# How far the later steps of a tile lie behind its sums in the third gather layer

### What does this kernel compute?

```python
def _sage_layer(x, src, dst, inv_deg, W_self, W_neigh, b):
    agg = jax.ops.segment_sum(x[src], dst, num_segments=N_NODES)
    mean = agg * inv_deg[:, None]
    return x @ W_self + mean @ W_neigh + b
...
h = _sage_layer(h, src, dst, inv_deg, W2_self, W2_neigh, b2)   # third layer
x = x + h
h = relu(layernorm(x))
Qh = h @ Wq + bq;  Kh = h @ Wk + bk;  Vh = h @ Wv + bv         # then per head:
s = sum(Qh * Kh) / sqrt(32)
```

### What was edited?

In the third layer TensorE now does, for tile t: the sums over the first block; then turn_normed and project of tile t-1; then the sums over the other blocks; then turn and products of tile t in the same turn of the loop. VectorE does residual, norm_fold and project_vector of tile t-1 between the one-hots of the first block and those of the others. ScalarE does all of its steps for one tile in their order. What each step computes is the same.

```diff
@@ -677,12 +677,13 @@
 
             idle_ps = banks[:, 3 if l < 2 else 7, :]
 
-            def sums(t):
+            def sums(t, behind_first=None):
                 b0, b1 = span(pe, t)
 
                 wait(pe, W["mean_made"], since("mean_made", l, t))
                 pe.matmul(agg[:, 0:D + 1], zeros[:, 0:P], zeros[:, 0:D + 1], start=True, stop=False)
-                with pe.Fori(b0, b1 + 1) as b:
+
+                def of_block(b):
                     pe.wait_ge(W["rows_ready"], since("rows_ready", l, b + 1))
                     for j in range(BJ):
                         pe.wait_ge(W["onehot_made"], since("onehot_made", l, (b + t) * BJ + j + 1))
@@ -690,6 +691,15 @@
                                   start=False, stop=False).then_inc(W["onehot_used"], 1)
                     for _ in range(4 if l < 2 else 2):
                         pe.matmul(idle_ps, zeros[:, 0:P], zeros[:], start=True, stop=True)
+                if behind_first is None:
+                    with pe.Fori(b0, b1 + 1) as b:
+                        of_block(b)
+                else:
+                    of_block(b0)
+                    behind_first()
+                    with pe.If(b0 < b1):
+                        with pe.Fori(b0 + 1, b1 + 1) as b:
+                            of_block(b)
                 pe.matmul(agg[:, 0:D + 1], zeros[:, 0:P], zeros[:, 0:D + 1], start=False, stop=True).then_inc(W["agg_done"], 1)
 
             def turn(t):
@@ -718,20 +728,20 @@
                 products(t)
 
             def last_layer_step(t):
+                def tile_before():
+                    if there(t - 1):
+                        turn_normed_tensor(pe, t - 1)
+                        project_tensor(pe, t - 1)
                 if there(t):
-                    sums(t)
-                if there(t - 1):
-                    turn(t - 1)
-                if there(t - 4):
-                    turn_normed_tensor(pe, t - 4)
-                if there(t - 2):
-                    products(t - 2)
-                if there(t - 4):
-                    project_tensor(pe, t - 4)
+                    sums(t, behind_first=tile_before)
+                    turn(t)
+                    products(t)
+                else:
+                    tile_before()
             if l < 2:
                 first_and_rest(pe, NT, step)
             else:
-                pipeline(pe, NT, 4, last_layer_step)
+                pipeline(pe, NT, 1, last_layer_step)
 
         def sage_vector(dve, l):
             def means(t):
@@ -763,22 +773,20 @@
 
             def last_layer_step(t):
                 def between():
-                    if there(t - 4):
-                        norm_fold_vector(dve, t - 4)
-                    if there(t - 3):
-                        residual(t - 3)
+                    if there(t - 1):
+                        residual(t - 1)
+                        norm_fold_vector(dve, t - 1)
+                        project_vector(dve, t - 1)
                 if there(t):
 
                     onehots(dve, l, t, *base_and_span(dve, l, t), behind_first=between)
                     means(t)
                 else:
                     between()
-                if there(t - 5):
-                    project_vector(dve, t - 5)
             if l < 2:
                 first_and_rest(dve, NT, step)
             else:
-                pipeline(dve, NT, 5, last_layer_step)
+                pipeline(dve, NT, 1, last_layer_step)
 
         def sage_scalar(act, l):
             to = by_partition(tables[l + 1]) if l < 2 else x1_dram
@@ -816,21 +824,14 @@
                 act.activation(root, var_eps, ACT.Sqrt).then_inc(Q["sqrt"], 1)
 
             def last_layer_step(t):
-                if there(t - 6):
-                    values_out_scalar(act, t - 6)
-                if there(t - 1):
-                    own_rows(t - 1)
-                if there(t - 4):
-                    norm_scalar(act, t - 4)
-                if there(t - 3):
-                    store(t - 3)
-                    root_of(t - 3)
-                if there(t - 2):
-                    x_load(t - 2)
-                if there(t - 1):
-                    take_turned(t - 1)
-                if there(t - 4):
-                    take_normed_scalar(act, t - 4)
+                own_rows(t)
+                x_load(t)
+                take_turned(t)
+                store(t)
+                root_of(t)
+                norm_scalar(act, t)
+                take_normed_scalar(act, t)
+                values_out_scalar(act, t)
             if l < 2:
                 first_and_rest(act, GS, step)
                 store(0, GS)
@@ -841,7 +842,10 @@
                 step(NT - 1)
                 store(NT - 1)
             else:
-                pipeline(act, NT, 6, last_layer_step)
+                last_layer_step(0)
+                with act.Fori(1, NT - 1) as t:
+                    last_layer_step(t)
+                last_layer_step(NT - 1)
                 act.wait_ge(Q["hln_out"], 16 * NT)
```

### What did one profiled run look like?

One profiled execution on the slowest core, in us unless ns is written; L12 is line 12 of the kernel. 1 busy time (PEld: TensorE's weight loads), 2 busy tenths in 40 slices (PEclk: granted clock), 3 DMA queues, 4 the chain that ended last, 5 costly groups with the idle time before them and its releaser, 6 DMA issues. The chain is left out here.

```text
span 4525.6 us, 80362 instructions
## 1 busy us (share of the span) xinstructions
PE 3547.2 (78%) x15394; PEld 2485.9 (55%) x16105; DVE 2116.6 (47%) x6178; ACT 503.5 (11%) x1176; POOL 3117.9 (69%) x3154
## 2 busy tenths in 40 slices
PE   4888888887888888887888888882676776767687
PEld 2555556564565565554666666661454554545534
DVE  4333333334333333333454455552676767767733
ACT  2000000000000000000011011110111111111112
POOL 4777777776777777776777777765777777777100
PEclk9999999999999999998999999995787887888899
DMA  6333333334333333333444444446545545444311
GB/s 205 105 114 115 115 105 115 114 105 115 114 105 114 114 105 114 114 105 110 127 133 130 131 133 127 133 120 133 150 135 148 141 136 150 135 142 130 98 66 57
DMA packets 279473, 549.58 MB, mean 121 GB/s; under 512 B 103262, under 2 KB 172710, under 8 KB 275502
## 3 DMA queue, kind: packets, MB, share of 16 engines
q0 software_dynamic: 150528, 414.45, 32.7%
q10 hardware_dynamic: 65998, 75.34, 5.0%
q1 hardware_dynamic: 62848, 58.74, 4.3%
HBM read 490.73 MB, written 56.75 MB: 121 GB/s over the span
## 5 line engine op out<-in xcount | busy, mean ns | idle before, releaser
L582 POOL DMA_INDIRECT arena<-h_table,idx_v x2352 | 2238.7, 952 | 797.3 <-issue 714.3
L689 PE MATMUL banks<-arena 128*128 x5856 | 1464.2, 395 | 289.0 <-SPq L604 261.4
L689 PEld LDWEIGHTS banks<-arena 128*128 128x128 f32 x5856 | 1108.8, 195 | 610.7 <-issue 424.5
L641 DVE TENSOR_SCALAR arena<-iota_t,dst_e 128x128 f32<-128x128 f32 x2928 | 843.0, 306 | 851.7 <-PE banks L689 571.1
L1005 POOL DMA_INDIRECT arena<-vs_table,idx_v x784 | 875.8, 1117 | 286.9 <-issue 282.7
L1205 PE MATMUL banks<-arena 128*128 x1952 | 519.7, 418 | 86.7 <-DVE arena L1507 86.1
L692 PE MATMUL banks<-zeros 128*128 128x512 bf16 x1730 | 503.1, 386 | 39.7 <-issue 3.7
L1205 PEld LDWEIGHTS banks<-arena 128*128 128x128 f32 x1952 | 366.6, 199 | 236.3 <-issue 164.6
L692 PEld LDWEIGHTS banks<-zeros 128*128 128x128 bf16 x2440 | 242.8, 100 | 233.1 <-issue 16.0
L739 DVE TENSOR_SCALAR small<-banks 128x1 f32<-128x1 f32 x147 | 23.2, 158 | 732.2 <-PE banks L693 732.2
L793 ACT ACTIVATE lhs<-banks 128x512 f32<-128x512 f32 x147 | 87.8, 597 | 2356.3 <-PE banks L703 1652.2
(11 more groups left out here) (239 smaller groups left out, 2449.0 us busy)
## 6 DMA issues: line engine op xcount, KB each, us to landing
arena<-h_table,idx_v POOLq DMA_INDIRECT x2352
arena<-dst_dram SPq DMA_DIRECT2D x14, 1792.0 KB
arena<-vs_table,idx_v POOLq DMA_INDIRECT x784
h_table<-arena ACTq DMA_DIRECT2D x12, 1024.0 KB
tiles<-hln_dram ACTq DMA_DIRECT2D x64, 128.0 KB
hc_dram<-lhs ACTq DMA_DIRECT2D x64, 128.0 KB
tiles<-vs_table ACTq DMA_DIRECT2D x63, 128.0 KB
vs_table<-arena ACTq DMA_DIRECT2D x49, 132.0 KB
```

The costliest lines, as they stand in the source:

```text
L582: pool.indirect_dma_start(ring[:, s * BJ + j, 0:width], None, table, bass.IndirectOffsetOnAxis(idx_v[:, half, n * BJ + j:n * BJ + j + 1], ...
L641: dve.tensor_scalar(onehot[:, j, :], iota_t[:], dst_e[:, bass.ds(b * BJ + j, 1)], None, ALU.is_equal).then_inc(W["onehot_made"], 1)
L689: pe.matmul(agg[:, 0:D + 1], onehot[:, j, :], ring[:, (b % SLOTS) * BJ + j, 0:D + 1], start=False, stop=False).then_inc(W["onehot_used"], 1)
```

### How fast was the old version?

| What | Before |
| --- | --- |
| time, median of 3 | 4525.74 us |
| the profiled execution, its time / its span | 4527.4 us / 4525.6 us |
| TensorE busy | 3547.2 us (78%) |
| GpSimd busy | 3117.9 us (69%) |
| VectorE busy | 2116.6 us (47%) |
| ScalarE busy | 503.5 us (11%) |
| gathers of the three layers (L582) | 2352, 2238.7 us busy, 797.3 us idle before them, 714.3 us of it issue |
| last gather of the third layer starts at | 3039.0 us |

### Did it help?

The kernel now needs 4.5% more time.

The change makes the kernel slower: 4730.43 us (median of 8 runs, 4728.05 to 4735.13) against 4528.3 us (median of 8 runs), a ratio of 1.0448 with a 95% interval of 1.0437 to 1.0459, or 202 us.

A forecast was written before the change was run, and what follows sets the result against it. It took GpSimd's gathers (20.0 us a tile) as the limit before, and a chain across three engines (23.3 us) after. Chain 145 us, drain 15 us less and clock 25 us more gave 4680 us, range 4610 to 4790.

The forecast's parts named there:

- The chain: Third layer: one tile's steps in order across three engines make a tile 23.3 us against 20.3, 145 us over 48 tiles.
- first block after 4.1 us: Third layer: the next tile's first sums start 4.1 us after the end of the sums, the second layer's order.
- project after 8.5: Third layer, TensorE: residual through turn and copy let project start an estimated 8.5 us after the end of the sums.
- second block after 14.4: Third layer: project 2.9 us, project_vector 2.5 us, then the next one-hots; the second block starts at about 14.4 us.
- the whole tile 23.3: Third layer: after the second block's start, four blocks of 2.2 us and the end give 23.3 us.
- The clock: Third layer, TensorE: if the granted clock, 1.00, falls in part, its matmuls stretch, for which 25 us are added.
- TensorE's busy share of the layer: Third layer: TensorE is busy about 75% after the change, not 86%.
- The drain: After the third layer's last sums: shorter by an estimated 15 us, with one tile left in place of several.
- The ring of 7 slots: Third layer: the ring of gathered rows holds enough rows for the tile's blocks.
- The case for the other side: VectorE and ScalarE finish within the first block's sums, gathers stay the limit, only drain saved: 4510 us; faster by over 0.2%: 0.06.

### Why was the prediction right on the direction and the mechanism, and what it mis-sized?

The forecast was 4680 us (4610 to 4790), slower with a chance of 0.89; 4730 us came out. It held that the change removes no work but makes TensorE wait in every tile, behind the first block of the sums, for a chain of steps of the tile before.

- **The main cause of the measured outcome is the place of project_vector on VectorE.** It stands ahead of the second block's one-hots, so TensorE waits about 3.5 us in every tile for a one-hot. With project_vector alone moved behind all the one-hots of the tile (and ScalarE's store of its result moved to match) the kernel took 4511 us in place of 4730, and a tile 20.05 us in place of 24.69, where it was 20.11 before the change: the whole loss of the steady part is gone, though these steps still lie one tile behind. The waits for norm, copy and mean, which the forecast counts in the same chain, are still there then (2.4 us a tile) and cost nothing.
- **The chain, sized at 3.0 us a tile, measured 3.65.** Step by step: first block after 4.1 us (measured 4.0), project after 8.5 (8.4), second block after 14.4 (14.8), the whole tile 23.3 (23.8). The tile before the change was taken as 20.3 us from the stretch looked at and is 20.11 on the mean of 48. With 12 matmuls of zeros in TensorE's wait, which keep its clock up and leave the chain alone, a tile took 23.76 us on the mean. So the two small errors (23.3 for 23.76, 20.3 for 20.11) add up to 0.65 us a tile, 31 us in all; this is the largest mis-sized term.
- **The clock, put at 25 us, cost 42 to 45.** With those 12 matmuls in the wait of 3.54 us, and nothing else changed, the time fell from 4730 to 4688 us and the block behind the wait took 2.0 us in each tile of the 250 us looked at, where some took 3.79. The forecast reasoned from TensorE's busy share of the layer; it was 76%, near the 75% forecast, but in the trace the clock drops behind the one long idle stretch of the tile, and only there. Whether the stretch or the share brings it down is not told apart by the filled wait, as it raised the share too, to 85%. The Trainium skill, "TensorE: Matmul & The Clock Gate", Part 1, tells of two levels, 1.2 and 2.4 GHz, set by how busy the engine has been of late ("activity releases the throttle"); the trace agrees on the two levels, with 3.79 against 1.90 us for the same block.
- **The drain, put at 15 us less, measured 20.1 less.** From the last tile's mean to the attention layer's first gather it took 42.0 us before and 21.9 after.
- **The ring of 7 slots is not the limit**, as forecast. GpSimd waits up to 6.2 us for a free slot after the change, but that follows from TensorE's late sums: with project_vector moved these waits are gone from the whole layer, though the ring is the same.
- **The case for the other side** said that 4510 us come out if VectorE and ScalarE finish within the first block's sums. With project_vector moved its time was reached, 4511 us, but in another way: the chain from the residual to the turn still overran the first block, with 1.1 us of waiting for norm, while the operations behind project no longer stood ahead of a one-hot.

The sum by what was measured: 3.65 x 48 = 175 us for the chain, about 42 to 45 us for the clock, 20 us off for the drain, 1 us before the first mean, about 200 us, against 200.3 us by which the attention layer's first gather moved.

With project_vector moved GpSimd is at its own pace again: in the third layer it waits for no slot, one gather starts every 1.251 us, 16 of them are 20.02 us, and the last starts at 3039.7 us, where it was 3039.0 before the change. A usual turn of TensorE takes 20.02 us as well and holds no wait for rows. So both are at their limit there, and making one of them faster alone is not shown to gain anything.

### What carries over to other kernels?

When stages of a pipeline are drawn together, ask of each engine what stands in its program ahead of the operation that the busiest engine needs next. Here six small operations of VectorE, 2.5 us of work on an engine that is under half busy, cost 4.6 us a tile in one place (0.9 of it matmuls at half clock) and nothing in another: behind the last one-hot of a tile, where VectorE waited anyway. At the same distance of one tile the kernel was 219 us slower or not by that place, with the store of the result moved along. A third order at this distance, with turn and project of the tile before behind all the sums and project_vector behind the mean, took 4594 us and 21.76 us a tile: project_vector stood ahead of the next tile's first one-hot, for which TensorE waited 1.75 us, and residual and fold ahead of the second block's, for 1.64 us. And the shorter drain, which the change does bring, showed as a gain (17 us against the kernel before) only once the steady part was free of the wait.

### What did the runs show of the hardware that was not expected?

A wait of about 3.5 us on TensorE didn't always bring the clock down: most tiles with it went on at full speed, and every few tiles the block behind it ran at 1.2 GHz (3.79 us, then in the next tile 3.45 us for the same 8 records). With 2.75 us of the wait filled by matmuls of zeros, and 0.95 us left idle, no block behind the wait was slowed, and nearly all tiles take 23.6 to 23.8 us. A shorter wait is no assurance: in the kernel before, in one of the last tiles, such a block of 8 records ran mostly at the lower clock behind a wait for rows of 2.57 us (the granted clock was 0.56 from 3007.00 to 3010.60), with TensorE busy for 7.06 of the 11.0 us ahead of it:

```profile
3007.03 3.52 PE L689 MATMUL banks<-arena 128*128 x8 [2.57 <-SPq L604]
```

What decides between these cases, no run here shows.
